# Gated-state-space block on one core: normalised y turned by transposing DMA instead of TensorE, q sums on one row, conv bias in the first tap

### What is the reference?

```python
xn = layernorm over channels of x, times ln_w, plus ln_b
z, xBC, dt = split(einsum('bchw,dc->bdhw', xn, in_proj_w))     # 512, 640, 8 channels
xBC = silu(depthwise_conv_3x3(xBC, conv_w) + conv_b)           # SAME padding
xs, Bg, Cg = xBC as (8 heads x 64), 64, 64 per token
dt = softplus(dt + dt_bias); A = -exp(A_log)
y = _ssd(xs * dt, dt * A, Bg, Cg, 256)                         # chunked scan over the 4096 tokens
y = y + D * xs
y = y * silu(z)
y = y * rsqrt(mean(y * y, axis=-1) + 1e-05) * rms_w
out = x + einsum('bld,cd->blc', y, out_proj_w)
```

### What does the change do?

- `normalise` (ACT) writes the high fp16 part of the normalised y straight to a new SBUF tile `yh`, token by token; `y_rest` (DVE) computes the low part from `yb` and the scale; a DMA with `transpose=True` from SP writes both parts turned into `ynt`. The PE transposes `y_turn`, the ACT copy `turned` and the DVE subtraction `turned_rest` are gone, and `t_ps` serves `xs` alone.
- `sum_q` has all 8 heads along its free dimension on one row per piece, and one slot instead of two; `sum_s` has one row per head and piece for both halves. The placing DMAs per group go from 48 to 18; the matmul of the sums contracts 96 rows.
- The conv bias goes into the first tap (VectorE and ScalarE), so that one SiLU serves the four tiles of `xs` (before: four, each with its own bias).
- The calls of all engines are reordered; SP runs unrolled instead of looped.

```diff
+        yh = sb("yh", [2, 2, DINNER], F16)
-        sum_s = sb("sum_s", [2, 2, TOK], BF16)
-        sum_q = sb("sum_q", [2, CH, HH, P], BF16)
+        sum_s = sb("sum_s", [2, TOK], BF16)
+        sum_q = sb("sum_q", [CH, HEADS, P], BF16)
...
# SP
+            def turn_y(t, c):
+                n, k = at_c(t, c)
+                if n.exists:
+                    sp.wait_ge(sem["yn_rest"], count("yn_rest", n, k))
+                    if k == 0:
+                        sp.wait_ge(sem["o_done"], count("o_done", n - 2))
+                    sp.dma_start(ynt[:, n.j % 2, :, :, k * P:(k + 1) * P], yh[:, k % 2].rearrange("p a d -> p (a d)"),
+                                 transpose=True).then_inc(dma["y_turned"][k % 2], 16)
...
+                    for c in range(CH):
+                        sp.dma_start(sum_s[a * HEADS:(a + 1) * HEADS, n.j % 2, c * P:(c + 1) * P],
+                                     pieces[c * HEADS:(c + 1) * HEADS, a, :]).then_inc(dma[name][0], 16)
+                    sp.dma_start(sum_q[PIECES * HEADS + a:PIECES * HEADS + a + 1, 0:2],
+                                 pieces[0:2 * HEADS, a, :]).then_inc(dma[name][1], 16)
...
+            def step(t):
+                place_last(t - 1, 1)
+                turn_y(t - 2, 3)
+                place(t - 2, 1)
+                place(t - 2, 2)
+                place_last(t - 1, 0)
+                place_last(t - 1, 2)
+                turn_y(t - 1, 0)
+                store(t - 2)
+                turn_y(t - 1, 1)
+                load(t - 1)
+                turn_y(t - 1, 2)
+                load_residual(t - 1)
+                place(t - 1, 0)
...
# PE
                     if m == 0:
-                        pe.wait_ge(sem["ynt_ready"], count("ynt_ready", n))
+                        for r, turned in enumerate(dma["y_turned"]):
+                            pe.wait_ge(turned, turned_all(n, CH - 2 + r))
...
-                for j in range(XT):
-                    last = pe.transpose(t_ps[:, 0, j * P:(j + 1) * P], yb[:, k, j * P:(j + 1) * P], ident[:])
-                last.then_inc(sem["yt_done"], 1)
...
# ACT
-                    act.activation(yb[:, k, :], yb[:, k, :], ACT.Copy, scale=rms[:, k % 2, 2:3]).then_inc(
+                    act.wait_ge(dma["y_turned"][k % 2], turned_all(n, k - 2))
+                    act.activation(yh[:, k % 2, 0, :], yb[:, k, :], ACT.Copy, scale=rms[:, k % 2, 2:3]).then_inc(
...
-                    act.activation(xs[:, n.j % 2, m, :], acc[:, m, r:r + ROWS, :].rearrange("p r w -> p (r w)"),
-                                   ACT.Silu, bias=cb_sb[:, m:m + 1]).then_inc(sem["conv_ready"], 1)
+                    act.activation(xs[:, n.j % 2], acc[:, 0:XT, r:r + ROWS, :].rearrange("p m r w -> p m (r w)"),
+                                   ACT.Silu).then_inc(sem["conv_ready"], 1)
...
# DVE
-                    dve.tensor_tensor(ynt[:, n.j % 2, 1, :, tok], t_ps[:, 0, :].rearrange("p (j q) -> p j q", j=XT),
-                                      ynt[:, n.j % 2, 0, :, tok], ALU.subtract).then_inc(sem["ynt_ready"], 1)
+                    dve.wait_ge(sem["yn_ready"], count("yn_ready", n, k))
+                    dve.scalar_tensor_tensor(yh[:, k % 2, 1, :], yb[:, k, :], rms[:, k % 2, 2:3], yh[:, k % 2, 0, :],
+                                             ALU.mult, ALU.subtract).then_inc(sem["yn_rest"], 1)
...
-                            last = dve.tensor_scalar(acc[:, m, o:o + nr, :], src[:, r:r + nr, :], w, None, ALU.mult)
+                            last = dve.tensor_scalar(acc[:, m, o:o + nr, :], src[:, r:r + nr, :], w, cb_sb[:, m:m + 1],
+                                                     ALU.mult, ALU.add)
```

More of the change, by code:

```diff
@@ L44 @@
 NEVER = -2.0 ** 100
+PAIR0 = 32
+SROWS = PAIR0 + P // 2
 SPLIT = ((0, 0), (0, 1), (1, 0))
@@ L96, in steps, with unrolled @@
             body(At(j, i))
-    for j in range(J0, J0 + LAST - (J0 + GPB * LOOPS) + 2):
+    for j in range(J0, J0 + LAST - (J0 + GPB * LOOPS) + 3):
         body(At(j, LOOPS))
+def unrolled(body):
+    for j in range(FIRST - 1, LAST + 3):
+        body(At(j, 0))
 def segments(g, dy):
@@ L127, in build @@
         sem = {k: ctx.enter_context(nc.semaphore(k)) for k in PER}
-        dma = {k: [ctx.enter_context(nc.semaphore(f"{k}{r}")) for r in range(2)]
-               for k in ("x_loaded", "xr_loaded", "out_stored", "hi_placed", "mid_placed", "lo_placed")}
+        dma = {k: [ctx.enter_context(nc.semaphore(f"{k}{r}")) for r in range(2 + k.endswith("placed"))]
+               for k in ("x_loaded", "xr_loaded", "out_stored", "y_turned", "hi_placed", "mid_placed", "lo_placed")}
         w_loaded = ctx.enter_context(nc.semaphore("w_loaded"))
@@ L226, in landed, with placed_all, pieces_free, turned_all @@
             return n.i * (GPB // 2 * 16) + 16 * (n.j // 2 + 1)
-        def placed_all(n):
+        def placed_all(n, per):
             if n.known is not None:
-                return max(n.known + 1, 0) * 2 * CH * 16
-            return n.i * (GPB * 2 * CH * 16) + (n.j + 1) * 2 * CH * 16
+                return max(n.known + 1, 0) * per * 16
+            return n.i * (GPB * per * 16) + (n.j + 1) * per * 16
+        def pieces_free(eng, n, name):
+            for placed, per in zip(dma[name], (CH, 1, 1)):
+                eng.wait_ge(placed, placed_all(n - 1, per))
+        def turned_all(n, k):
+            if n.known is not None:
+                return 16 * max((n.known * CH + k) // 2 + 1, 0)
+            return n.i * (GPB * CH // 2 * 16) + 16 * ((n.j * CH + k) // 2 + 1)
         def after_conv(n):
@@ L280, in load, with load_residual @@
                     sp.dma_start(xb[:, n.j % 2], image(x, n)).then_inc(dma["x_loaded"][n.j % 2], 16)
-            def step(t):
-                load(t + 3)
+            def load_residual(t):
                 n = t - 2
@@ L287, in step, with place @@
                     sp.dma_start(xr[:, n.j % 2], image(x, n)).then_inc(dma["xr_loaded"][n.j % 2], 16)
+            def place(t, a):
                 n = t - 1
                 if n.exists:
[L290 to L301, removed]
+                    name, ready = (("hi_placed", "acs_hi"), ("mid_placed", "acs_mid"), ("lo_placed", "acs_lo"))[a]
+                    sp.wait_ge(sem[ready], count(ready, n))
+                    sp.wait_ge(sem["d_done"], count("d_done", n - 1, 3))
+                    for c in range(CH):
[3 more added lines that the diff above has]
+                                 pieces[0:2 * HEADS, a, :]).then_inc(dma[name][1], 16)
@@ new lines, in place_last @@
+            def place_last(t, a):
+                n = t - 2
+                if n.exists:
+                    name, ready = (("hi_placed", "acs_hi"), ("mid_placed", "acs_mid"), ("lo_placed", "acs_lo"))[a]
+                    sp.wait_ge(sem[ready], count(ready, n))
+                    sp.wait_ge(sem["d_done"], count("d_done", n - 1, 7))
+                    sp.dma_start(sum_q[PIECES * HEADS + a:PIECES * HEADS + a + 1, 2:4],
+                                 pieces[2 * HEADS:4 * HEADS, a, :]).then_inc(dma[name][2], 16)
@@ L305, in step @@
                     sp.dma_start(image(out, n), xr[:, n.j % 2]).then_inc(dma["out_stored"][n.j % 2], 16)
-            steps(sp, step)
+            def step(t):
[12 more added lines that the diff above has]
+                place(t - 1, 0)
+            unrolled(step)
             for stored in dma["out_stored"]:
@@ L413, in exponents @@
                 tok = slice(k * P, (k + 1) * P)
-                if k == 0 and j == 0:
+                if k in (0, 2) and j == 0:
                     for name in ("hi_placed", "mid_placed", "lo_placed"):
-                        for placed in dma[name]:
-                            pe.wait_ge(placed, placed_all(n))
+                        if k == 0:
+                            pe.wait_ge(dma[name][0], placed_all(n, CH))
+                        pe.wait_ge(dma[name][1 + k // 2], placed_all(n, 1))
                 pe.wait_ge(sem["m_ready"], count("m_ready", n, 2 * k + j - 1))
-                pe.matmul(d_ps[:, 0, :], sum_s[:, j, n.j % 2, tok],
-                          sum_q[:, n.j % 2, k].rearrange("p h q -> p (h q)"),
+                pe.matmul(d_ps[:, 0, :], sum_s[0:SROWS, n.j % 2, tok],
+                          sum_q[0:SROWS, k, j * HH:(j + 1) * HH, :].rearrange("p h q -> p (h q)"),
                           start=True, stop=True).then_inc(sem["d_done"], 1)
@@ L440, in x_turn @@
                 if k == 0:
[L441 to L444, removed]
+                    pe.wait_ge(sem["conv_ready"], count("conv_ready", n, 0))
+                pe.wait_ge(sem["dx_ready"], count("dx_ready", n, k - 1))
                 for j in range(XT):
@@ L485, in state @@
                 last.then_inc(sem["state_done"], 1)
[L487 to L496, removed]
-                for j in range(XT):
-                    last = pe.transpose(t_ps[:, 0, j * P:(j + 1) * P], yb[:, k, j * P:(j + 1) * P], ident[:])
-                last.then_inc(sem["yt_done"], 1)
-            def step(t):
```

(240 more changed lines are left out.)

107 lines of the change are left out of this document (35 added, 72 removed).

### What does the profiler show before the change?

The page is one execution under the profiler, slowest core; times in us unless marked ns, Lnnn a source line. Parts: engine busy times, 40 slices in busy tenths (PEclk is TensorE's granted clock), DMA queues, the critical chain, the costliest instruction groups (busy, mean ns, idle before and its releaser), DMA issues. The chain is left out here.

```text
span 2853.2 us, 63037 instructions
## 1 busy us (share of the span) xinstructions
PE 2744.5 (96%) x17155; PEld 1771.9 (62%) x17155; DVE 2645.1 (93%) x4561; ACT 2484.3 (87%) x4904; POOL 2586.3 (91%) x2474
## 2 busy tenths in 40 slices
PE   2699999999999999999999999999999999999997
PEld 1356666666666666666666666666666666666665
DVE  5799999999999999999999999999999999999984
ACT  2698998998998999998998899998998898998874
POOL 3799999999999999999999999999999999999973
PEclk8899999999999999999999999999999999999998
DMA  1010110110110110110110110110111111111000
GB/s 54 24 39 25 47 47 25 47 48 25 47 46 26 47 47 25 47 48 25 47 47 25 48 47 25 47 47 26 47 47 37 35 47 36 36 47 38 19 32 31
DMA packets 78721, 110.19 MB, mean 39 GB/s; under 512 B 28912, under 2 KB 28912, under 8 KB 78192
## 3 DMA queue, kind: packets, MB, share of 16 engines
q1 hardware_dynamic: 78320, 105.63, 11.1%
HBM read 68.86 MB, written 33.55 MB: 36 GB/s over the span
## 5 line engine op out<-in xcount | busy, mean ns | idle before, releaser
L1156 POOL TENSOR_TENSOR acc<-acc,pr 128x504 f32<-128x504 f32 (+4 forms) x1104 | 1228.0, 1115 | 85.3 <-ACT pr L717 54.9
L970 DVE SCALAR_TENSOR_TENSOR acc<-u_ps,cw_sb,acc 128x504 f32<-128x504 f32 (+5 forms) x1656 | 1137.3, 693 | 21.1 <-issue 6.7
L717 ACT ACTIVATE pr<-a_ps,cw_sb 128x504 f32<-128x504 f32 (+2 forms) x1024 | 647.1, 674 | 47.9 <-POOL acc L1156 46.5
L469 PEld LDWEIGHTS y_ps<-xdt,em 128*128 128x128 f32 x4096 | 484.1, 192 | 66.4 <-issue 52.0
L469 PE MATMUL y_ps<-xdt,em 128*128 128x64 f32 x4096 | 503.2, 276 | 2.6 <-DVE yb L904 2.6
L405 PE MATMUL m_ps<-ynt,wo_sb 128*128 128x512 f16 x1536 | 354.5, 381 | 4.6 <-ACT rstd L571 2.3
L895 DVE SCALAR_TENSOR_TENSOR em<-d_ps,gm_btok 128x512 f32<-128x512 f32 x512 | 347.7, 679 | 11.7 <-ACT d_ps L625 11.3
L1078 POOL TENSOR_TENSOR yb<-yb,z 128x512 f32<-128x512 f32 x256 | 326.0, 1274 | 25.4 <-DVE yb L912 25.4
L1078 POOL TENSOR_TENSOR yb<-yb,dx 128x512 f32<-128x512 f32 x256 | 325.9, 1273 | 6.7 <-DVE yb L904 6.3
L625 ACT ACTIVATE d_ps<-d_ps 128x512 f32<-128x512 f32 x512 | 298.3, 583 | 22.3 <-PE d_ps L419 20.2
L353 PE MATMUL u_ps<-xn,w_sb 128*128 128x512 f16 x1152 | 282.6, 382 | 0.5 <-DVE acc L970 0.5
(11 more groups left out here) (134 smaller groups left out, 5472.4 us busy)
## 6 DMA issues: line engine op xcount, KB each, us to landing
xb<-in_x SPq DMA_DIRECT2D x64, 512.0 KB, 4.2
xr<-in_x SPq DMA_DIRECT2D x64, 512.0 KB, 3.7
out<-xr SPq DMA_DIRECT2D x64, 512.0 KB, 3.5
sum_s<-pieces SPq DMA_DIRECT2D x1536, 1.0 KB
sum_q<-pieces SPq DMA_DIRECT2D x1536, 1.0 KB
z<-in_w_in SPq DMA_DIRECT2D x1, 1160.0 KB, 5.3
z<-in_w_out SPq DMA_DIRECT2D x1, 512.0 KB, 5.9
cw_sb<-in_conv_w SPq DMA_DIRECT2D x1, 22.5 KB, 5.0
```

The costliest lines, as they stand in the source:

```text
L469: last = pe.matmul(y_ps[:, 0, h * HD:(h + 1) * HD], em[:, k % 2, h, :], xdt[:, k % 2, h * HD:(h + 1) * HD], start=True, stop=True)
L717: last = act.activation(pr[:, add % NPR, r:r + nr, u0:u1], src[:, r:r + nr, u0:u1], ACT.Copy, scale=w)
L970: last = dve.scalar_tensor_tensor(dst, src[:, r:r + nr, u0:u1], w, dst, ALU.mult, ALU.add)
L1156: last = pool.tensor_tensor(dst, dst, pr[:, q % NPR, r:r + nr, u0:u1], ALU.add)
```

### How fast was the old version?

| | |
|---|---|
| time, median of 3 | 2856.87 us (2856.84 to 2856.91) |
| the profiled execution's own time | 2854.89 us |
| its span (first to last instruction) | 2853.2 us |
| mean granted TensorE clock | 0.989 |
| PE busy | 2744.5 us (96%) |
| PE weight load (PEld) busy | 1771.9 us (62%) |
| DVE busy | 2645.1 us (93%) |
| ACT busy | 2484.3 us (87%) |
| POOL busy | 2586.3 us (91%) |
| DMA queue q1 | 78,320 packets, 105.63 MB, 11.1% of 16 engines' span |

### Faster or slower?

The edit cost 0.71% of the run time.

The changed kernel takes 2876.04 us (median of 4 runs, 2875.43 to 2879.36) against 2856.89 us before in the same comparison: a ratio of 1.0071 (95% interval 1.0060 to 1.0083). It is 19 us slower. The forecast was 2778 us, in a range from 2738 to 2865.

What follows compares the result with a forecast made beforehand. TensorE bounds the kernel at 43.2 us a step; after the change VectorE would, at 41.3, with steps of 41.9 to 42.0. Saving 1.25 us over 62 full steps, 78 us, gives about 2779; predicted 2778 us, range 2738 to 2865.

Steps and rivals of the forecast that it cites:

- TensorE binds, and the turning of y leaves it: Mid-run step: TensorE busy 43.1 to 43.2 of 43.2 us; turning y, 155.8 us (2.4 a step), leaves it about 40.8.
- VectorE gains nothing: VectorE's step: subtraction (685 ns, 256 times) replaced by another operation of the same 128x512 elements; VectorE at 41.3 us.
- GpSimd is untouched.: GpSimd's step: the change leaves its work alone, 39.4 to 41.0 us, within 1 us of VectorE's limit.
- A step as the same in all groups: Whole run: a mid-run step of 43.2 us falls by 1.25 us in each of 62 full steps.
- The transposing transfers as the way to the other side: Four transfers a step at 10 us or more fill one queue; 44.5 us a step, about 2937 us; slower at 0.19.
- The size of the gain: Per step: 41.9 to 42.0 us, 1.25 less, 78 us over 62 steps; at most 1.9 a step, 118 us.

### Why was the prediction wrong?

**The cause.** 2778 us were forecast, 78 us less than before; the kernel takes 19 us more. The change does give what the prediction saw in it, and more: without its two side costs the kernel takes 2737.6 us, 121 us less than the kernel before, which took 2858.6 beside it. They take it all back. The larger is that the new operation for the low part of y reads two tensors from SBUF, on VectorE, while GpSimd works on SBUF: with one of the two read from PSUM instead (its values are then not y's), the changed kernel falls from 2876.0 to 2772.2 us, 104 us. The smaller is that TensorE's loop now branches at a place where nothing is queued: with the loop cut elsewhere and the order of work kept, it falls to 2832.7 us, 43 us. Both together give 138 us, so the cut is worth 35 us on top of the operand.

**TensorE binds, and the turning of y leaves it.** Right in kind. TensorE's busy time fell from 2744.5 to 2663.0 us, and in the middle of the run from 99.6% to 95.5%. That is 82 us of the 156 that were to leave it; with both costs away it is 132 us (2613.0).

**"VectorE gains nothing": the new operation for the low part counted at 685 ns like the old one, for the same 128x512 elements.** This is the step that failed. The operation was priced by its elements, and not by where its operands lie. The old one read one tensor from PSUM and one from SBUF; the new one reads both from SBUF, and takes 1175 ns in the mean: 0.74 to 0.75 us where no GpSimd operation was running, and otherwise until 0.57 us, in the mean, after the running one ended. Read from PSUM and SBUF, it takes 739 ns with GpSimd running. The Trainium skill, "SBUF — State Buffer", § Who interferes with whom, says that a VectorE instruction with two SBUF inputs contends with a GpSimd instruction that reads SBUF. The same page of the Trainium skill, § Summary: rules for kernel authors, says that the second of them to issue is blocked until the first has finished. The trace agrees: 0.57 us of the operation's 0.74 come after the end of GpSimd's, in the mean of 248 cases.

**"GpSimd is untouched."** This failed with the former. None of its operations was changed, but its busy time rose from 2586.3 to 2691.8 us, 0.41 us for each of the 256 operations of the low part, since it is shut out in its turn; with the operand in PSUM it is 2579.3 us. So the engine that was to stand within 1 us of the limit became part of it. That one operand is enough was shown in the kernel before: with its subtraction reading SBUF instead of PSUM, and nothing else changed, that kernel takes 2947.3 us instead of 2857.9, GpSimd's busy time rises by 113 us, and the subtraction takes 1073 ns.

**A step as the same in all groups.** The prediction worked with one mean step and gave the new order of the calls no price and no reason why it should have none. Six of the steps became 49.4 to 50.5 us long. TensorE's branch back to the top of its loop of eight steps takes 3.3 to 3.6 us before and after. Before, 13 to 15 matmuls that were issued ahead began in that time. After, the loop's last call is one matmul that had just waited for VectorE; TensorE idled 3.8 to 4.0 us, the clock was then granted at the lower level (1.2 GHz) for part of the next 5 us (0.66 in the mean around the branch that was looked at), and VectorE and ScalarE stood waiting for its results, 4.7 and 6.0 us there. The traces show what goes with the branch: in each of the 42 branches back, six in each of the seven kernels, a packet of 16 KB on a queue of instruction packets begins 0.9 to 1.5 us into the branch and takes 0.9 to 1.4 us, and the branch ends 1.3 to 1.5 us after it, whether the branch is short or long; a second follows 4.0 to 5.4 us after the branch began. Elsewhere these packets come 18 to 20 us apart in the median. The Trainium skill, "Runtime: NRT & Kernel Launch", § Instruction fetch mechanics, says that a taken branch whose target is out of the window of fetched code stalls for a fetch. The packets agree with that. No run left the fetch out, so that the branch waits for nothing else is not shown; that the idle time is the branch's is, since it went when the branch was moved behind issued work.

**The transposing transfers as the way to the other side**, landing in 10 us or more, with a step of 44.5 us. The wrong rival, in mechanism and price. They land in 3.1 us, and with them left out the kernel takes 2862.7 us, about 13 us less, with both costs as before. What these 13 us are is open, but for 6.5 us in the drain. The rival's own sum does not close either: a step 1.5 us longer than 43.2 is 44.7, not 44.5.

**The size of the gain.** 1.25 us a step were forecast, on the ground that three engines within 1 us of each other do not reach zero idle. A step was also taken as 43.2 us from the length of a window; start to start it is 42.6, in which VectorE works 40.8 and not 41.3 us. With both costs away a step is 40.9, 1.7 us less, and TensorE, VectorE and GpSimd stand at 98 to 99%. So 1.9 us a step, 118 us, which the prediction named as the most, was the better estimate, but that it nearly meets the 121 us is partly luck: of the 118 us between the two traced executions 103 lie in the steps and 14 in the drain, which it did not count.

### What carries over to other kernels?

When work moves between PSUM and SBUF, look at the operands of what remains: a VectorE operation with two SBUF tensors, in a kernel where GpSimd is as busy as in these two, has to be priced at its own time plus a wait for a GpSimd operation, and GpSimd has to be charged as well (here 0.44 us on each of the two for each operation: 1175 against 739 ns, and 2691.8 against 2579.3 us over 256 of them). When calls are reordered in a looped kernel, see what stands just before TensorE's branch, which took 3.3 to 4.1 us here, against 0.04 to 0.06 us on the other engines: it should be a block of work whose waits are long over, not a single awaited instruction.

### What did the runs show that was not expected?

- The branch of TensorE's loop takes 3.3 to 4.1 us in every kernel that ran here, and those of VectorE, ScalarE and GpSimd 0.04 to 0.06 us; moving TensorE's behind twelve issued matmuls was worth 43 us, and 35 us where the operand was in PSUM as well: 6 to 7 us for each of the six turns, nearly twice the branch itself.
- The cost of the two-SBUF operation (104 us) is near what it adds to one of the two engines, and not the sum of both (VectorE 111 us, from 2620.4 to 2731.6, and GpSimd 112.5 us, from 2579.3 to 2691.8): the two losses do not add up in the kernel's time.
- Three engines can be held at 98 to 99% at the same time by a fixed order of calls (396.8, 395.3 and 392.4 of 400 us).
